# Batch norms from per-block statistics, one block in each last pass, an early fit of the second convolution, and an output bias added beforehand

**Trace summary.** One profiled execution on the slowest core, in us unless ns is written; L12 is line 12 of the kernel. 1 busy time (PEld: TensorE's weight loads), 2 busy tenths in 40 slices (PEclk: granted clock), 3 DMA queues, 4 the chain that ended last, 5 costly groups with the idle time before them and its releaser, 6 DMA issues.

```text
span 1204.7 us, 17996 instructions
## 1 busy us (share of the span) xinstructions
PE 954.3 (79%) x7393; PEld 620.1 (51%) x7393; DVE 569.0 (47%) x1652; ACT 407.5 (34%) x889; POOL 80.6 (7%) x102
## 2 busy tenths in 40 slices
PE   1357999988999999799699883868865767666996
PEld 0246667765555569555454452655435434343653
DVE  4799999959410117400401750723633643334212
ACT  1448999936520005600100410733113311221300
POOL 2100000000000000000000017040033000120000
PEclk9769999999999998699899987878996886879899
DMA  7320000044000000200000025532113100141001
GB/s 203 119 61 2 1 2 2 2 166 175 1 1 1 1 1 3 110 1 1 1 1 1 1 77 187 166 106 93 31 55 88 42 1 1 34 156 55 1 2 55
DMA packets 39636, 60.34 MB, mean 50 GB/s; under 512 B 3790, under 2 KB 30561, under 8 KB 39032
## 3 DMA queue, kind: packets, MB, share of 16 engines
q1 hardware_dynamic: 31042, 38.10, 9.4%
q0 software_dynamic: 4592, 17.86, 4.8%
q10 hardware_dynamic: 3910, 3.12, 1.0%
HBM read 33.01 MB, written 30.85 MB: 53 GB/s over the span
## 4 chain that ended last, share of the span: by engine, by line
PE 52%; DVE 31%; ACT 6%; issue 5%; DMA 3%; another core or an unknown queue 3%; POOL 0%; ACTq 0%; DVEq 0%; POOLq 0%; SPq 0%
PE psum L2774 23%; PE psum L2239 11%; DVE region L990 6%; DVE region L983 6%; PE psum L2548 3%; PE psum L2742 2%; PE psum L2144 2%; PE psum L2625 1%; DVE region L1494 1%; PE psum L2616 1%; PE psum L2169 1%; DMA nodebuf<-in_x 1%; ACT region L2052 1%; DVE region L1228 1%
## 5 line engine op out<-in xcount | busy, mean ns | idle before, releaser
L2774 PE MATMUL psum<-adj,region 128*128 128x448 fp8e4 x1050 | 201.4, 353 | 0.0
L2774 PEld LDWEIGHTS psum<-adj,region 128*128 128x128 f16 x1050 | 102.9, 98 | 93.3 <-issue 0.2
L2239 PE MATMUL psum<-adj,region 128*128 128x448 fp8e4 x700 | 135.7, 355 | 3.1 <-DVE region L1221 3.1
L2169 PE MATMUL psum<-region 128*128 128x200 bf16 (+2 forms) x1176 | 111.2, 229 | 20.4 <-DVE region L990 20.3
L2169 PEld LDWEIGHTS psum<-region 128*128 128x128 bf16 x1176 | 93.3, 99 | 54.8 <-DVE region L990 30.2
L2239 PEld LDWEIGHTS psum<-adj,region 128*128 128x128 f16 x700 | 68.9, 99 | 66.8 <-issue 5.4
L1974 ACT ACTIVATE region<-psum 128x512 fp8e4<-128x512 f32 (+6 forms) x111 | 61.8, 599 | 119.8 <-PE psum L2762 39.7
L2774 PE MATMUL psum<-region 128*128 128x448 fp8e4 (+2 forms) x426 | 85.7, 364 | 13.5 <-DVE region L1683 13.5
L1836 ACT ACTIVATE adj<-psum 128x400 fp8e4<-128x400 f32 x196 | 86.8, 518 | 19.3 <-PE psum L2173 18.6
L1494 DVE CAST region<-psum 128x512 fp8e4<-128x512 f32 (+2 forms) x87 | 47.6, 598 | 96.6 <-issue 45.8
L2144 PE MATMUL psum<-adj,region 128*128 128x448 fp8e4 x350 | 92.1, 356 | 0.0
(11 more groups left out here) (352 smaller groups left out, 1223.0 us busy)
## 6 DMA issues: line engine op xcount, KB each, us to landing
adj_table<-adj SPq DMA_DIRECT2D x1, 10000.0 KB, 27.2
edge_table<-edges SPq DMA_DIRECT2D x1, 4656.0 KB
region<-dk_dram SPq DMA_DIRECT2D x2, 1568.0 KB, 8.1
adj_table<-region SPq DMA_DIRECT2D x1, 2704.0 KB, 9.6
half_table<-region SPq DMA_DIRECT2D x2, 832.0 KB, 6.5
node_table<-region SPq DMA_DIRECT2D x1, 1650.0 KB, 8.2
xs_dram<-nodebuf SPq DMA_DIRECT2D x1, 1600.0 KB, 5.4
nodebuf<-xs_dram SPq DMA_DIRECT2D x1, 1600.0 KB, 6.7
```

Source lines behind the costliest of these rows:

```text
L2169: pe.matmul(psum[:, q % BUILD_BANKS, i * KEYS + k0:i * KEYS + k1], hot_lo[:, r, c, j, :, i], hot_key[:, r, c, j, k0:k1, i], start=(n == 0) ...
L2239: last = pe.matmul(psum[:, b, 0:BLOCK], weight(t, k), adj[:, t * PAD + b * BLOCK:t * PAD + (b + 1) * BLOCK], start=(t == 0 and k == 0), st ...
L2774: last = pe.matmul(psum[:, b, 0:width], here[:, t, k, :], rows, start=(t == 0 and k == 0), stop=(t == n_src - 1 and k == 1))
```

**Starting point.**

| | us |
| --- | --- |
| median of 3 runs | 1206.28 (1205.39 to 1207.49) |
| the profiled execution's span | 1204.7 |
| PE busy | 954.3 (79%) |
| DVE busy | 569.0 (47%) |
| ACT busy | 407.5 (34%) |
| chain of waits, PE / DVE / ACT / issue | 52% / 31% / 6% / 5% |

**Computes.**

```python
def gcn_conv(x, W, b, src, dst, mask, n):
    h = x @ W
    ew = mask.astype(h.dtype)
    deg = 1.0 + jax.ops.segment_sum(ew, dst, num_segments=n)
    dinv = jax.lax.rsqrt(deg)
    norm = dinv[src] * dinv[dst] * ew
    agg = jax.ops.segment_sum(h[src] * norm[:, None], dst, num_segments=n)
    agg = agg + h * (1.0 / deg)[:, None]
    return agg + b

def bn_train(x, g, beta):
    m = jnp.mean(x, axis=0)
    v = jnp.mean((x - m) ** 2, axis=0)
    return (x - m) * jax.lax.rsqrt(v + EPS) * g + beta

x = gcn_conv(x, in_W, in_b, src, dst, mask, n)                        # "in"
for i in range(DEPTH):                                                # "dn", DEPTH = 3
    x = gcn_conv(x, dn_W[i], dn_b[i], src, dst, mask, n)
    x = jax.nn.relu(bn_train(x, dn_g[i], dn_beta[i]))
    xs.append(x)
    x2, src2, dst2, mask2, idx = topk_pool(x, pool_w[i], src, dst, mask, k)   # keeps half of the nodes
    ...
x = jax.nn.relu(gcn_conv(x, bot_W, bot_b, src, dst, mask, n))         # "bot"
for i in range(DEPTH):                                                # "up"
    ...
    x = jnp.concatenate([xf, xs[DEPTH - 1 - i]], axis=1)
    x = gcn_conv(x, up_W[i], up_b[i], src, dst, mask, n)
    x = jax.nn.relu(bn_train(x, up_g[i], up_beta[i]))
return gcn_conv(x, out_W, out_b, src, dst, mask, n)                   # "out"
```

**Change tried.**

- The column blocks are divided into passes so that the last pass of every convolution has one block: at level 0 four, two and one; at level 1 three and one; at levels 2 and 3 one and one.
- Batch norm statistics are taken from each block with `bn_stats` after it has been scaled out of PSUM, and joined with `bn_aggr`; the centring pass and the squares on ScalarE are gone. The mean goes into a shift that the scale and ReLU applies, which is done in parts (`X_PARTS`), and its readers wait for the part they read.
- The bias of "in" is added per block, and the next convolution's products wait for the pass that made their columns. The fit of the second convolution uses a bound made from the bound of "in" and a largest degree (`MOST_DEGREE_ROOT`), and its two small matmuls stand within the second pass of "in".
- The output bias is added to the rows that the result is added to, before the first pass of "out" is taken out; the last pass of "out" leaves two groups of tiles to turn, where it was four.
- The matmuls that TensorE repeats before each scoring (`spin`) are 20, 18 and 16, where they were 40, 36 and 24.

```diff
-PASSES = (((0, 4), (4, BLOCKS)), ((0, 4),), ((0, 2),), ((0, 2),))
-SPLITS = (((0, HALF), (HALF, NODES)), ((0, 7 * P), (7 * P, LEVEL_NODES[1])), ((0, 4 * P), (4 * P, LEVEL_NODES[2])), None)
-HALF_TILE = (12, 7, 4)
+PASSES = (((0, 4), (4, 6), (6, BLOCKS)), ((0, 3), (3, 4)), ((0, 1), (1, 2)), ((0, 1), (1, 2)))
+X_PARTS = ((4 * P, HALF, NODES), (3 * P, 8 * P, LEVEL_NODES[1]), (2 * P, LEVEL_NODES[2]))
+MOST_DEGREE_ROOT = 20.0
+assert MOST_DEGREE_ROOT ** 2 > SLOTS + 1
...
+            in_slot = CONVS[1][2]
+            step(nc.vector.tensor_scalar(bounds[:, in_slot:in_slot + 1], psum[:, 2, 16:17], MOST_DEGREE_ROOT, magnitude[:, V_IN_B:V_IN_B + 1],
+                                         ALU.mult, ALU.add))
...
-                def add_bias(c0, c1):
-
-                    if c1 == COLS:
-                        step(v.memset(agg_t[:, COLS:PAD], 0.0))
-                    v.tensor_scalar(agg_t[:, c0:c1], agg_t[:, c0:c1], vec(V_OUT_B), None, ALU.add).then_inc(out_ready, 1)
+                def add_bias():
+
+                    dve.wait_ge(xs_in, 3 * DMA)
+                    v.memset(agg_t[:, COLS:PAD], 0.0)
+                    step(v.tensor_tensor(tiles(nodebuf[:]), tiles(nodebuf[:]),
+                                         out_bias.rearrange("p (o f) -> p o f", o=1).broadcast_to((P, TILES, P)), ALU.add))
 
                 def add_rows(g):
 
                     t0, n = GROUPS4[g]
-                    dve.wait_ge(xs_in, 2 * DMA)
                     dve.wait_ge(final_turned, g + 1)
                     v.tensor_tensor(nodebuf[:, t0 * P:(t0 + n) * P], nodebuf[:, t0 * P:(t0 + n) * P],
-                                    psum[:, g, 0:n * P] if g < OUT_EARLY else psum[:, g - OUT_EARLY, 0:n * P], ALU.add).then_inc(final_ready, 1)
+                                    psum[:, g % OUT_BANKS, 0:n * P], ALU.add).then_inc(final_ready, 1)
+
+                def fit_first():
+
+                    v.tensor_scalar(abs_in.bitcast(I32), weights[:, in_slot:in_slot + 1, :].bitcast(I32), 0x7FFFFFFF, None, ALU.bitwise_and
+                                    ).then_inc(abs_ready, 1)
+                    dve.wait_ge(bound_ready, 2)
+                    fit_powers(1, 2, psum[:, 7, 17:18])
+                    fit_weights(1)
...
-                    if i in UNSCALED:
-                        source = nodes_t if i == 1 else level_x[3][:, 0:LAYOUT_NODES[3]]
-                        step(v.tensor_reduce(bounds[:, slot:slot + 1], source, AX.X, ALU.max, apply_absolute_value=True))
-                        if i == 1:
-                            v.tensor_scalar(abs_w.bitcast(I32), weights[:].bitcast(I32), 0x7FFFFFFF, None, ALU.bitwise_and).then_inc(abs_ready, 1)
-                        else:
-                            v.tensor_scalar(abs_up.bitcast(I32), weights[:, slot:slot + 2, :].bitcast(I32), 0x7FFFFFFF, None, ALU.bitwise_and).then_inc(abs_ready, 1)
+                    if i == 5:
+                        step(v.tensor_reduce(bounds[:, slot:slot + 1], level_x[3][:, 0:LAYOUT_NODES[3]], AX.X, ALU.max, apply_absolute_value=True))
+                        v.tensor_scalar(abs_up.bitcast(I32), weights[:, slot:slot + 2, :].bitcast(I32), 0x7FFFFFFF, None, ALU.bitwise_and).then_inc(abs_ready, 1)
...
                         dve.wait_ge(db_in, DMA)
                     if kind == "up" and level == 0:
                         dve.wait_ge(xs_in, DMA)
+                    if kind == "out":
+                        add_bias()
                     for n, (b0, b1) in enumerate(PASSES[level]):
                         dve.wait_ge(sums_done, before(C_PASSES, i) + n + 1)
-                        for b in range(b0, b1 if i in ups else b0):
+                        for b in range(b0, b1):
                             c0, width = COL_BLOCKS[level][b]
-                            last = v.scalar_tensor_tensor(agg[:, c0:c0 + width], psum[:, b, 0:width], unfit[:, i:i + 1], skip_total[level][:, c0:c0 + width],
-                                                          ALU.mult, ALU.add)
+                            if i in ups:
+                                last = v.scalar_tensor_tensor(agg[:, c0:c0 + width], psum[:, b, 0:width], unfit[:, i:i + 1],
+                                                              skip_total[level][:, c0:c0 + width], ALU.mult, ALU.add)
+                            else:
+                                v.scalar_tensor_tensor(agg[:, c0:c0 + width], psum[:, b, 0:width], unfit[:, i:i + 1], d_row[:, c0:c0 + width],
+                                                       ALU.mult, ALU.mult).then_inc(sums_out, 1)
                         if i in ups:
                             step(last)
                         for b in range(b0, b1 if i in ups else b0):
                             c0, width = COL_BLOCKS[level][b]
-                            v.scalar_tensor_tensor(agg[:, c0:c0 + width], agg[:, c0:c0 + width], 1.0, d_row[:, c0:c0 + width],
-                                                   ALU.mult, ALU.mult, accum_out=block_sums[:, b:b + 1]).then_inc(sums_out, 1)
-                        for b in range(b0, b0 if i in ups else b1):
+                            v.tensor_tensor(agg[:, c0:c0 + width], agg[:, c0:c0 + width], d_row[:, c0:c0 + width], ALU.mult).then_inc(sums_out, 1)
+                        for b in range(b0, b1):
                             c0, width = COL_BLOCKS[level][b]
-                            v.scalar_tensor_tensor(agg[:, c0:c0 + width], psum[:, b, 0:width], unfit[:, i:i + 1], d_row[:, c0:c0 + width],
-                                                   ALU.mult, ALU.mult, accum_out=block_sums[:, b:b + 1]).then_inc(sums_out, 1)
-                        if kind == "out":
-                            dve.wait_ge(sums_out, before(C_BLOCKS, i) + b1)
-                            add_bias(COL_BLOCKS[0][b0][0], COL_BLOCKS[0][b1 - 1][0] + BLOCK)
-                            for g in range(OUT_EARLY if n == 0 else 0):
+                            dve.wait_ge(sums_out, before(C_BLOCKS, i) + b + 1)
+                            if norm is not None:
+                                last = v.bn_stats(block_stats[:, b, :], agg[:, c0:min(c0 + width, LEVEL_NODES[level])])
+                            elif kind == "in":
+                                last = v.tensor_scalar(nodes_t[:, c0:c0 + width], agg[:, c0:c0 + width], vec(V_IN_B), None, ALU.add)
+                            elif kind == "bot":
+                                last = v.tensor_scalar(agg[:, c0:c0 + width], agg[:, c0:c0 + width], vec(V_BOT_B), 0.0, ALU.add, ALU.max)
+                        if kind == "in":
+                            last.then_inc(xt_ready, 1)
+                            if n == 0:
+                                v.memset(nodes_t[:, COLS:PAD], 0.0)
+                                fit_first()
+                        elif kind == "out":
+                            for g in range(*OUT_GROUPS[n]):
                                 add_rows(g)
-                    if kind == "out":
-                        break
-                    dve.wait_ge(sums_out, before(C_BLOCKS, i + 1))
-                    if norm is None:
-                        bias = vec({"in": V_IN_B, "bot": V_BOT_B}[kind])
-                        if kind == "in":
-                            step(v.memset(nodes_t[:, COLS:PAD], 0.0))
-                            v.tensor_scalar(nodes_t[:, 0:COLS], agg_t[:, 0:COLS], bias, None, ALU.add).then_inc(xt_ready, 1)
-                            dve.wait_ge(xt_ready, 1)
-                        elif kind == "bot":
-                            real = x[:, 0:LAYOUT_NODES[3]]
-                            step(v.memset(x[:, LAYOUT_NODES[3]:PITCH[3]], 0.0))
-                            step(v.tensor_scalar(agg, agg, bias, 0.0, ALU.add, ALU.max))
-                            v.scalar_tensor_tensor(real, d_row, 0.0, agg, ALU.is_gt, ALU.mult).then_inc(xt_ready, 1)
-                            dve.wait_ge(xt_ready, before(C_X, i + 1))
-                    else:
+                        elif n == 0:
+                            real = LEVEL_NODES[level] if norm is not None else LAYOUT_NODES[level]
+                            if level > 0:
+                                v.memset(x[:, real:PITCH[level]], 0.0)
+                    if kind == "bot":
+                        step(last)
+                        v.scalar_tensor_tensor(x[:, 0:LAYOUT_NODES[3]], d_row, 0.0, agg, ALU.is_gt, ALU.mult).then_inc(xt_ready, 1)
+                    if norm is not None:
                         normed += 1
                         g, beta, bias = ((V_DN_G, V_DN_BETA, V_DN_B) if kind == "dn" else (V_UP_G, V_UP_BETA, V_UP_B))
-                        total, minus_mean, inv, gain, half, sq0, sq1 = (bn[:, k:k + 1] for k in range(7))
-                        if kind == "dn" and level > 0 or i in ups:
-                            step(v.memset(x[:, LEVEL_NODES[level]:PITCH[level]], 0.0))
```

(117 more changed lines are left out.)

**Predicted.** Bound: the chain of waits between convolutions, where nothing overlaps. Savings at "in", the batch norms and the end sum to 42.7 us; less 3 for second passes leaves 40, so 1166 us, range 1156 to 1179.

**Effect.** Change in run time: -3.5%.

The changed kernel takes 1164.11 us (median of 4 runs, 1161.55 to 1167.75), the kernel before 1206.88 us (4 runs): 42.8 us less, a ratio of 0.9646 with a 95% interval of 0.9617 to 0.9674. The profiled execution is the slowest of the four (1167.75 us, span 1165.7 us), so the two spans differ by 39.0 us only.

The account below looks back on a forecast made before the run.

Parts of the forecast that it names:

- nothing overlaps between convolutions: Gaps between convolutions: TensorE is through with the sums, and VectorE's and ScalarE's work before its next lies on the waiting chain.
- "In": Gap after "in": sums start about 3 us after the last; 13 us saved, less 2 for the fit inside the second pass.
- Batch norms: Norms after convolutions: one block left, statistics 0.6 us; saves 7 at "up" level 0, 5 at "dn" level 0, less at smaller levels.
- "Up" at level 1: Batch norm gap of "up" at level 1: about 6 us saved.
- Second passes at levels 2 and 3: Running over all tiles after the last part, they add up to 1.6 us in three or four convolutions: 3 in all.
- End: End of kernel: one block instead of three, no bias, two groups instead of four; last add some 3.7 us sooner.
- The way to end slower: TensorE waits in extra passes; fewer repeated matmuls halve its clock through scoring and sums: eats 40 us, 1215 us; slower 0.03.

**Why the prediction was right.**

The main cause of the measured 42.8 us is that less work stands between a convolution's last sums and TensorE's next work. Put back alone, the old norms cost 20.0 us (by the ratios 18.7: 13.5 for their longer chain, 5.2 for a clock that fell because the shortened filler no longer covered it), the old passes 16.9 us, and the old fit of the second convolution 9.8 us. They sum to 46.7 us, more than the whole: the 5.2 us of clock are a loss that the kernel before didn't have, as its filler was long enough (clock 1.00 from 660 to 672 us). Without them the ratios give 13.5, 16.7 and 10.9 us, 41 in all. The fourth part, the output bias added beforehand, was not put back alone; with the old passes put back the end still came 1.0 us sooner after the last sums than before (11.0 against 12.0 us).

- **The forecast said: nothing overlaps between convolutions, so what leaves the gaps leaves the time.** Right. VectorE's busy time rose from 569.0 to 572.8 us while the kernel became 3.5% faster.
- **"In": 13 us saved in the gap, 2 us lost in its second pass.** Right: 16.0 us from the last sums to the next became 2.6, and the sums of "in" themselves took 1.8 us longer, 1.19 us of it TensorE's wait for the small operation before the bound.
- **Batch norms: the centring pass and the squares go, and the statistics instruction was estimated at 0.6 us, as any VectorE operation of that width.** Right: 0.62 us for 437 columns. (Centring and squares stood from 1108.0 to 1112.2 us before, not from 1106: the first 2 us of that stretch were the last blocks' scaling and single-column steps.) At "up" level 0 the gap went from 13.1 to 6.4 us (7 forecast), at "dn" level 0 4.5 us were saved (5 forecast), then 4.3 and 2.2 (4.5 and 2.5). The Trainium skill, page "VectorE: DVE Perf Modes", section on the TRN2 errata, gives (N + 151) / 0.96 ns for an fp32 tensor_tensor, which for 437 columns is 612 ns, an estimate from that page; the multiplication of 448 columns took 0.62 us here, so for it the trace agrees. The statistics come out at the same length.
- **"Up" at level 1: 6 us saved.** This step failed: 2.7 us were saved in the gap. The forecast counted one block in the gap because one block is in the last pass. But a pass hides the previous blocks only as long as it lasts. This one lasts about 2.3 us, and VectorE needs 4.7 us for the three blocks before it (1.69 + 1.52 + 1.50, since the skip adds a third operation), so it reaches the last block 2.5 us late. With a single pass at levels 1 to 3 TensorE waited for 12.01 us there, with two passes 9.94: the split is worth 2 us. Doing the ReLU in parts helped at level 0, where the products start 0.96 us after it begins instead of 1.73. It did not help here: the next products wait for all of it, and its three parts take 2.25 us where two took 1.97.
- **Second passes at levels 2 and 3 cost 3 us in all, as they run after the tile parts are ready.** This term was too large. Where it can be read closely, from the fit's bound after "bot" to the last sums of "up" level 2, the second pass costs 1.0 to 1.3 us (20.0 us in the five kernels that have it, 18.7 to 19.0 in the three that don't), and saves 0.9 us in the gap behind it. From the scoring of "dn" level 2 to the last sums of "bot" the time fell by 1.6 us (46.9 to 45.3), and from the scoring of "dn" level 1 to the last sums of "dn" level 2 by 0.7 us (95.1 to 94.4); two kernels that are alike in the latter stage differ by some 3 us, so a cost of 1 us could hide in it. Three us in all are not seen. This miss and the one before have opposite signs and a similar size. That the total came as close to 40 us as it did is therefore in part luck.
- **End: one block instead of three, no bias and two groups of tiles instead of four were to save 3.7 us.** Mis-sized: 5.1 us. The last add came 3.6 us sooner, as forecast; but the last store, of two groups of tiles instead of four, was through 4.5 instead of 6.1 us after it, and 6.2 us with the four groups put back.
- **The way to end slower: extra passes that make TensorE wait, and a clock at half with fewer repeated matmuls.** It didn't happen. Of its first half there are the 1.19 us of waiting in "in"; its second half depended on the length of the norm, and the runs show it. With the norm as short as it is now, 20 repeated matmuls leave TensorE idle for 1.01 us and the clock at 1.00; with the old norm behind the same 20, it idled for 4.54 us and the clock was 0.52 afterwards, which is nearly all at the lower of its two levels (1.2 of 2.4 GHz). That cost some 5 us, not 40. The Trainium skill, page "TensorE: Matmul & The Clock Gate", Part 1, says that the clock is gated by how busy the engine has been lately, and that this gate has these two levels only. For the low clock behind idle time the traces agree; but in the kernel before it was also 0.50 from 480 to 488 us, in the layer ahead of "in", with TensorE recorded as busy for all 8 us, so the recorded busy time alone doesn't tell the level.

**What to carry to other kernels.**

Where stages can't overlap, look at what stands between the last matmul of one and the first of the next, and make the last pass the smallest, so that everything before it is finished behind it; but check that the last pass lasts as long as the vector engine's work on the pass before. A bound worked out early, in place of a reading of the data, takes a whole chain out of such a gap, and what follows also runs faster when TensorE has not stood idle (24 product matmuls took 2.84 instead of 5.25 us). Matmuls that only keep the clock up have to be fitted again whenever the gap they fill changes: too few cost some 5 us here, too many some 4, both near the limit of what the runs can tell apart.

**What the runs showed of the hardware.**

TensorE's granted clock fell at a place where neither the change nor any idle time stood. The kernel before, and then the changed one, in nearly the same instructions of the layer ahead of "in":

```profile
448.00:454.00 6.00, 6.00 (x53) 6.00 (x52) 0.46 (x2) 0.00 (x0) 0.00 (x0) 0.94 0.01 3
454.00:462.00 8.00, 8.00 (x61) 8.00 (x62) 7.33 (x32) 3.56 (x22) 0.00 (x0) 0.83 0.00 0
```

```profile
448.00:456.00 8.00, 8.00 (x55) 8.00 (x53) 0.43 (x1) 0.00 (x0) 0.00 (x0) 0.71 0.01 2
456.00:464.00 8.00, 8.00 (x49) 8.00 (x50) 6.60 (x29) 3.25 (x20) 0.00 (x0) 0.65 0.00 0
```

TensorE is recorded as busy throughout in both, with a clock of 0.94 and 0.83 in one execution and of 0.71 and 0.65 in the other, and the first product of "in" comes 3.3 us later (504.73 against 501.45; the first sums 2.5 us later). In both the fall comes after some 448 us, where fifty matmuls of one column each begin; they take 5.90 us before and 7.84 us in the changed kernel. Over the same 16 us, from 448 to 464, the mean clock is 0.90 in the kernel before and 0.68 in the changed one. The fall stands in the traces of all eight kernels: 0.90 in one of the others and 0.68 in the remaining five. What makes it fall was not tried. It may be part of the spread of some 6 us within the runs of one kernel; that wasn't tested. It is why single stages were compared here rather than spans.
